# Attention scores over four row groups of 32, and the query/key roots as one GpSimd power

## What was changed

The keys are written by ScalarE in two copies, one for each head of a pair (the scale and bias are zeroed for the other head's rows). A score matmul then uses 32 rows of the array (two heads) and 256 columns, eight of them per tile, the four row groups into four banks; both halves of a tile's heads are one step. The scores of a head thus lie in another order, `head_at`. The roots are one `pow` on GpSimd over 128 x 32, and the statistics of the row norm, the exponentials and the context are moved in the lists.

```diff
-            def diagonals(t):
-                pool.wait_ge(s("k_t_ready"), 2 * (t + 1))
-                for g in range(G):
-                    reuse(pool, "scores_ready", G * t + (g + 1 - G))
-                    pool.tensor_tensor(k_diag[:, g, :, :], k_t[:, g, :].unsqueeze(1).broadcast_to([P, HG, P]),
-                                       head_mask[:, :].unsqueeze(2).broadcast_to([P, HG, P]), ALU.mult).then_inc(s("k_diag_ready"), 1)
+            def root_qk(t):
+                pool.wait_ge(s("qk_var_ready"), t + 1)
+                reuse(pool, "qkn_ready", t)
+                pool.tensor_tensor(root[:, :], qk_var[:, :], minus_half[:, :], ALU.pow).then_inc(s("root_ready"), 1)
 ...
             def attention(t):                                   # GpSimd
-                if there(t + 1):
-                    diagonals(t + 1)
+                if there(t + 2):
+                    root_qk(t + 2)
                 if there(t - 1):
                     rstd_x1(t - 1)
 ...
             def take_qk(t):                                     # ScalarE
                 act.wait_ge(s("qk_t_ps"), t + 1)
-                reuse(act, "k_diag_ready", G * t)
-                act.activation(k_t[:, :, 0:MAIN], tk[:, :, 0:MAIN], ACT.Identity, scale=wb[:, 2:3], bias=wb[:, 3:4]).then_inc(s("k_t_ready"), 1)
-                act.activation(k_t[:, :, MAIN:P], tk[:, :, MAIN:P], ACT.Identity, scale=wb[:, 4:5], bias=wb[:, 5:6]).then_inc(s("k_t_ready"), 1)
-                reuse(act, "scores_ready", G * t)
+                if at(t, 0):
+                    act.wait_ge(s("wb_k_ready"), 1)
+                reuse(act, "scores_ready", t)
+                for a in range(2):
+                    act.activation(k2[:, :, a, 0:MAIN], tk[:, :, 0:MAIN], ACT.Identity, scale=wb_k[:, a, 0:1], bias=wb_k[:, a, 1:2]).then_inc(s("k2_ready"), 1)
+                    act.activation(k2[:, :, a, MAIN:P], tk[:, :, MAIN:P], ACT.Identity, scale=wb_k[:, a, 2:3], bias=wb_k[:, a, 3:4]).then_inc(s("k2_ready"), 1)
                 act.activation(q_t[:, :, :], tq, ACT.Identity, scale=wb[:, 0:1], bias=wb[:, 1:2]).then_inc(s("q_t_ready"), 1)
 ...
             def attention(t):                                   # ScalarE
                 if there(t - 1):
                     take_ctx(t - 1)
-                if there(t):
-                    exps(t, 1)
                 if there(t + 1):
                     take_qk(t + 1)
 ...
                     norm_x1(t - 1)
                 if there(t + 1):
                     exps(t + 1, 0)
+                    exps(t + 1, 1)
                 if there(t - 1) and not at(t, B):
                     take_xn1(t - 1)
 ...
             def var_qk(t, meanwhile):                           # VectorE
-                link(dve.tensor_scalar(qk_var[:, :], qk_ss[:, :], 1.0 / HD, EPS_QK, ALU.mult, ALU.add), lambda: meanwhile(0))
-                link(dve.tensor_scalar(qk_bits[:, :], qk_var[:, :].bitcast(i32), 1, None, ALU.arith_shift_right))
-                link(dve.tensor_scalar(root[:, :].bitcast(i32), qk_bits[:, :], -1.0, float(0x5F3759DF), ALU.mult, ALU.add), lambda: meanwhile(1))
-                for i in range(3):
-                    link(dve.scalar_tensor_tensor(root_sq[:, :], root[:, :], -0.5, root[:, :], ALU.mult, ALU.mult))
-                    if i == 0:
-                        meanwhile(2)
-                    link(dve.tensor_tensor(root_err[:, :], root_sq[:, :], qk_var[:, :], ALU.mult))
-                    link(dve.scalar_tensor_tensor(root[:, :], root_err[:, :], 1.5, root[:, :], ALU.add, ALU.mult))
+                reuse(dve, "root_ready", t)
+                dve.tensor_scalar(qk_var[:, :], qk_ss[:, :], 1.0 / HD, EPS_QK, ALU.mult, ALU.add).then_inc(s("qk_var_ready"), 1)
+                meanwhile(0)
             def norm_qk(t):
+                dve.wait_ge(s("root_ready"), t + 1)
 ...
-            def softmax_shift(t, g):
+            def softmax_shift(t, g, meanwhile):
-                dve.wait_ge(s("scores_ready"), G * t + g + 1)
+                dve.wait_ge(s("scores_ready"), t + 1)
                 for side, c0, c1 in sides:
                     last = dve.tensor_reduce(smax[:, side, hs], sc[:, :, c0:c1], X, ALU.max)
                 link(last)
+                meanwhile(g + 1)
 ...
-                if there(t + 2):                                # VectorE, attention(t)
-                    var_qk(t + 2, lambda part: stats_x1(t - 1, part) if there(t - 1) else None)
-                    norm_qk(t + 2)
+                stats = lambda part: stats_x1(t - 1, part) if there(t - 1) and there(t + 2) else None
+                if there(t + 2):
+                    var_qk(t + 2, stats)
 ...
                 if there(t + 1):
-                    softmax_shift(t + 1, 0)
+                    softmax_shift(t + 1, 0, stats)
+                if there(t + 2):
+                    norm_qk(t + 2)
+                if there(t + 1):
+                    softmax_shift(t + 1, 1, stats)
                 if there(t):
                     take_context(t)
-                if there(t + 1):
-                    softmax_shift(t + 1, 1)
 ...
-            def scores(t, g):                                   # TensorE
+            def scores(t):
                 pe.wait_ge(s("q_t_ready"), t + 1)
+                pe.wait_ge(s("k2_ready"), 4 * (t + 1))
-                pe.wait_ge(s("k_diag_ready"), G * t + g + 1)
-                reuse(pe, "prob_t_ready", G * t + (g + 1 - G))
-                for half in range(2):
-                    last = mm(bank[4 + 2 * g + half], q_t[:, g, :],
-                              k_diag[:, g, half * HG // 2:(half + 1) * HG // 2, :].rearrange("p h c -> p (h c)"), start=True, stop=True)
+                reuse(pe, "prob_t_ready", G * t)
+                for g in range(G):
+                    for r in range(RG):
+                        rows = slice(32 * r, 32 * (r + 1))
+                        last = mm(bank[4 + r][:, g * 2 * P:(g + 1) * 2 * P], q_t[rows, g, :], k2[rows, g, :, :].rearrange("p a c -> p (a c)"),
+                                  start=True, stop=True)
                 last.then_inc(s("scores_ready"), 1)
 ...
                 if there(t + 1):                                # TensorE, attention(t)
-                    scores(t + 1, 0)
+                    scores(t + 1)
 ...
-                if there(t + 1):
-                    scores(t + 1, 1)
                 if there(t):
                     turn_ctx(t)
```

More of the change, by code:

```diff
@@ L78, in gated_xattn_peer_kernel @@
         iota_row = sb("iota_row", [P, P], bf16)
-        minus_half = sb("minus_half", [P, B])
+        minus_half = sb("minus_half", [P, 2 * H])
         bqk = sb("bqk", [P, 2 * D])
@@ L83, in gated_xattn_peer_kernel @@
         wb = sb("wb", [P, 6])
+        parity = sb("parity", [P, 2])
+        wb_k = sb("wb_k", [P, 2, 4])
         bo_t = sb("bo_t", [P, D])
@@ L108, in mask_area @@
             return area[:, i * PAIRS * P // 2:(i + 1) * PAIRS * P // 2].bitcast(bf16).rearrange("p (a b) -> p a b", a=a)
-        k_diag = heads_area(0, H).rearrange("p (g h) c -> p g h c", g=G)
+        RG = P // 32
+        k2 = area[:, 0:2 * G * P].rearrange("p (g a c) -> p g a c", g=G, a=2)
+        place = [(r, g, a) for r in range(RG) for g in range(G) for a in range(2)]
+        head_at = [g * HG + 2 * r + a for r, g, a in place]
         shifted = heads_area(1, H)
@@ L126, in gated_xattn_peer_kernel @@
         q_t = area2[:, 3584:3840].rearrange("p (g c) -> p g c", g=G)
-        k_t = area2[:, 3840:4096].rearrange("p (g c) -> p g c", g=G)
         wret_sb = area4[:, 0:1024].rearrange("p (c n) -> p c n", n=P)
@@ L141, in gated_xattn_peer_kernel @@
         qk_var = sb("qk_var", [P, 2 * H])
-        qk_bits = sb("qk_bits", [P, 2 * H], i32)
         root = sb("root", [P, 2 * H])
-        root_sq = sb("root_sq", [P, 2 * H])
-        root_err = sb("root_err", [P, 2 * H])
         smax = sb("smax", [P, 2, H])
@@ L352, in _ @@
                                     base=0, pattern=[[-HD, HG]], channel_multiplier=1))
-            link(pool.affine_select(out=head_mask[:, :], in_=head_mask[:, :], compare_op=ALU.is_ge, fill=0.0,
-                                    base=HD - 1, pattern=[[HD, HG]], channel_multiplier=-1))
+            pool.affine_select(out=head_mask[:, :], in_=head_mask[:, :], compare_op=ALU.is_ge, fill=0.0,
+                               base=HD - 1, pattern=[[HD, HG]], channel_multiplier=-1).then_inc(s("head_mask_ready"), 1)
             link(pool.memset(side_mask[:, :], 1.0))
@@ L650, in _ @@
             dve.wait_ge(s("side_mask_ready"), 1)
+            dve.wait_ge(s("head_mask_ready"), 1)
+            link(dve.tensor_reduce(parity[:, :], head_mask[:, :].rearrange("p (r a) -> p a r", a=2), X, ALU.add))
+            dve.wait_ge(s("wb_in"), 16)
+            dve.tensor_tensor(wb_k[:, :, :], wb[:, 2:6].unsqueeze(1).broadcast_to([P, 2, 4]), parity[:, :].unsqueeze(2).broadcast_to([P, 2, 4]),
+                              ALU.mult).then_inc(s("wb_k_ready"), 1)
```

(8 more changed lines are left out.)

## The program it belongs to

```python
q = _ln((x @ Wq + bq).reshape(b, s1, H, HD), qn_w, qn_b)      # H = 16 heads, HD = 16
k = _ln(kv[..., :HD], kn_w, kn_b)
k_dca = _ln(kv_dca[:, :, 0], kn_dca_w, kn_dca_b)
ctx     = softmax(q @ k.T     * SCALE) @ v                     # 112 main keys
ctx_dca = softmax(q @ k_dca.T * SCALE) @ v_dca                 # 16 extra keys
x = x + tanh(g_xattn) * ((ctx + ctx_dca) @ Wo + bo)
# _ln: (t - mean) * rsqrt(var + 1e-6) * w + b over the 16 elements of a head
```

## The kernel as it stood

| what | value |
|---|---|
| time, median of 3 runs | 439.84 us (437.22 to 442.46) |
| the profiled execution, its time and its span | 441.93 us, 440.2 us |
| busy over the span: PE, VectorE, ScalarE, GpSimd | 374.6, 351.5, 212.8, 51.4 us |
| chain of waits, share: VectorE, PE | 39%, 35% |
| first L663 to last L663 (8 tiles) | 17.9 to 125.4 us |
| score matmuls L961, 128x512, x64 (two records each) | 37.9 us, 727 ns each |
| key diagonals L386 on GpSimd, 128x1024, x16 | 30.0 us, 1895 ns each |
| exponentials L442, 128x1024, x16 | 16.9 us, 1057 ns each |
| Newton steps of one tile, L674 to the last L681 | 113.52 to 117.60 us |

### Profiler output for the unedited kernel

The page is one execution under the profiler, slowest core; times in us unless marked ns, Lnnn a source line. Parts: engine busy times, 40 slices in busy tenths (PEclk is TensorE's granted clock), DMA queues, the critical chain, the costliest instruction groups (busy, mean ns, idle before and its releaser), DMA issues.

```text
span 440.2 us, 12418 instructions
## 1 busy us (share of the span) xinstructions
PE 374.6 (85%) x4765; PEld 314.2 (71%) x4780; DVE 351.5 (80%) x1179; ACT 212.8 (48%) x452; POOL 51.4 (12%) x57
## 2 busy tenths in 40 slices
PE   0839898989988997846799999899999999993996
PEld 0625666757766685826789799798898898882985
DVE  3798789779778335688987988989989989988770
ACT  1203452463463471462674764764764746744510
POOL 2453321430430400000000000000000000000000
PEclk9976989998998898886899999999999999998889
DMA  7205306000000000040500500500403205005000
GB/s 230 73 23 163 113 1 209 19 13 5 18 0 1 0 1 1 2 191 4 194 3 2 205 4 1 204 0 21 183 0 115 89 0 199 5 0 205 5 13 13
DMA packets 14659, 27.88 MB, mean 63 GB/s; under 512 B 4770, under 2 KB 12964, under 8 KB 13476
## 3 DMA queue, kind: packets, MB, share of 16 engines
q1 hardware_dynamic: 14628, 27.46, 17.9%
HBM read 26.28 MB, written 1.18 MB: 62 GB/s over the span
## 4 chain that ended last, share of the span: by engine, by line
DVE 39%; PE 35%; issue 14%; ACT 6%; DMA 3%; POOL 1%; DVEq 1%; SPq 1%; ACTq 0%; POOLq 0%
PE wide L1152 9%; PE wide L1133 6%; DVE wt_hi L877 6%; PE wide L961 4%; PE bank L978 3%; DVE qk_bits L674 3%; DVE pick L786 2%; DVE area L842 2%; DVE z_k L853 2%; DVE area L852 2%; DVE side_i L812 2%; PE bank L1133 2%; PE bank L1080 2%; PE bank L1161 2%; PE bank L926 2%
## 5 line engine op out<-in xcount | busy, mean ns | idle before, releaser
L1161 PE MATMUL bank<-up_sb,area 128*128 128x256 f32 x256 | 57.2, 382 | 0.7 <-ACT area L562 0.7
L1161 PEld LDWEIGHTS bank<-up_sb,area 128*128 128x128 f32 x256 | 48.0, 190 | 7.0 <-ACT area L562 0.8
L1152 PEld LDWEIGHTS wide<-wt_hi,area 128*128 128x128 bf16 x1536 | 40.5, 97 | 13.0 <-DVE wt_hi L877 8.0
L1152 PE MATMUL wide<-wt_hi,area 128*128 128x32 bf16 x1536 | 41.4, 178 | 8.4 <-DVE wt_hi L877 8.4
L523 ACT ACTIVATE area<-wide 128x512 bf16<-128x512 f32 x72 | 41.1, 600 | 9.0 <-PE wide L1101 6.9
L842 DVE TENSOR_TENSOR area<-lo_hi_k,iota_row 128x2048 bf16<-128x2048 bf16 x32 | 38.8, 1220 | 1.3 <-issue 1.3
L386 POOL TENSOR_TENSOR area<-area,head_mask 128x1024 f32<-128x1024 f32 x16 | 30.0, 1895 | 78.4 <-ACT area L434 78.4
L961 PE MATMUL wide<-area 128*128 128x512 f32 x64 | 37.9, 727 | 0.8 <-POOL area L386 0.5
L442 ACT ACTIVATE area<-area 128x1024 f32<-128x1024 f32 x16 | 16.9, 1057 | 43.2 <-DVE area L697 43.2
L1133 PE MATMUL wide<-area 128*128 128x32 bf16 x1152 | 31.7, 177 | 5.7 <-DVE area L827 5.5
L1133 PEld LDWEIGHTS wide<-area 128*128 128x128 bf16 x1152 | 30.3, 96 | 6.1 <-DVE area L827 5.8
(11 more groups left out here) (159 smaller groups left out, 736.7 us busy)
## 6 DMA issues: line engine op xcount, KB each, us to landing
area<-lo_scratch SPq DMA_DIRECT2D x8, 2048.0 KB, 7.3
up_sb<-up SPq DMA_DIRECT2D x1, 2048.0 KB, 9.2
x<-x SPq DMA_DIRECT2D x1, 1024.0 KB, 7.0
area<-x_t SPq DMA_DIRECT2D x8, 128.0 KB, 2.0
wup_sb<-w_up_t SPq DMA_DIRECT2D x1, 1024.0 KB, 5.1
down_sb<-down_t SPq DMA_DIRECT2D x1, 1024.0 KB, 5.0
out<-y_out SPq DMA_DIRECT2D x8, 128.0 KB, 6.8
area<-w_kv SPq DMA_DIRECT2D x1, 512.0 KB, 3.9
```

Source lines behind the costliest of these rows:

```text
L1152: last = mm(bank[scatter_bank[q]][:, j * 2 * EC:(j + 1) * 2 * EC], pick_k[:, pair, :], wt_hi[:, part, pair, :], start=part == 0, stop=part ...
L1161: last = mm(bank[2][:, 0:D], wt_e[:, c, :], up_sb[:, c, :], start=c == 0, stop=c == EC - 1)
```

## Forecast, written ahead of the run

The attention round was taken as bound by the context's transpose waiting for ScalarE's copy L464: 3.4 us more in about five rounds, 17 us, plus 5 at the start, minus 4 in the last rounds, +18 us: 458 us, between 444 and 474.

## On the chip

The kernel now needs 7.9% more time.

The changed kernel takes 473.87 us (median; 472.43 to 475.19) against 438.68 us for the kernel before: 1.0787 times as long, 95% interval 1.0704 to 1.087.

A forecast was written before the change was run, and what follows sets the result against it.

The forecast's parts named there:

- The chain through ScalarE's list: Attention round: row's norm at 13.9 us, then both exponentials, 2.1 us, before L464, which moves to 16.4; round becomes 19.7 us.
- The power's length: GpSimd roots in the attention round: an estimated 5.4 us for 32 columns, delaying the query/key norm to 10.4 us.
- Side by side row groups: TensorE's attention scores: if the four row groups run side by side, they shrink from about 3.8 us per tile to some 1.1.
- The clock: TensorE: a lower clock from more idling would push the total further up; no size was given.
- The last rounds: End of the attention stage: the last rounds, without powers or diagonals, give back about 4 us.
- The start: Start of the kernel: loses about 5 us, as the first powers stand behind GpSimd's other work.

## Review

### Why the prediction was right in its mechanism and too low in its size

The kernel took 473.9 us, where 458 was forecast: at the very upper end of the stated range (444 to 474), with nearly twice the loss that was added up. The main cause of the 35 us (473.9 against 438.7) is a pair of things, each of which hides behind the other. The change moved the row's variance behind the second maximum, and put the second exponential beside the first ahead of the copy of the normed row, so the context's transpose, behind which TensorE starts the next round, waits for all of them. And TensorE's clock falls to 1.2 GHz in every round: in four of the five as the scores or the context matmuls behind them run, until the end of the next projections or later. With the lists reordered, so that this copy stands ahead of the exponentials and the context ahead of the second softmax half, the kernel took 465.8 us, with only extra matmuls in TensorE's idle stretches 467.6 us, with both 439.7 us, 1.0003 of the kernel before. All three kept the GpSimd power and the row groups, so neither of these as such made the loss, though the first power makes the start longer. The extra matmuls were 25 a round where they stood alone and 10 where they stood with the order; in the one case they had a longer idle stretch to fill.

- **The chain through ScalarE's list: right.** The prediction said that both exponentials would stand between the row's norm and the copy that frees the bank, and that this copy would end the round. In the trace the transpose at 126.13 us waited for that copy (1.56 us idle), with the two exponentials (1.99 us) right before it and the row's norm at 123.23 before those.
- **The power's length: right, but not its price.** Extrapolated from one and seven columns, 5.4 us; measured 5.44 us. The prediction had it push the query and key norm 0.9 us later. In one of the five rounds it ended as the first softmax half did (119.81 and 119.79 us); in the other four the norm waited 0.47 to 0.64 us for it. That is no more than the Newton steps cost in its place: with them back on VectorE the five rounds took 103.9 us instead of 104.6, and only the start was shorter, by 4.5 us.
- **Side by side row groups: right.** About 1.1 us was estimated for the scores; at full clock they take 1.15 us, where the two halves took 3.86 us before (1.98 and 1.88). The Trainium skill, page "TensorEngine Tiling (Array Packing)", section "Theoretical Speedup", gives up to four times for a small dimension of at most 32; the trace agrees, with 3.4 times. It saves little here, since the scores now wait for both halves of the evacuation.
- **The clock: the step that failed.** The sum took full clock; a lower one was named only as a push further up. Over the five rounds it was 0.66 instead of 0.96. At 1.2 GHz the stretch from the transpose to the next query bias (VectorE's first step on a tile) took 4.29 us where 2.9 were put in, and that is what makes the round 20.9 us instead of the predicted 19.7: with extra matmuls alone, in a round at full clock, this stretch took 2.90 us and the round 19.5. Slow scores added nothing: in the round where they took 1.67 us, and in that at full clock, where they took 1.15, the query and key norm began 10.3 us after the query bias (10.4 were predicted). The context matmuls, 7.04 us instead of 3.65, are what keeps the round long once the lists are in order (20.2 us a round at a clock of 0.66).
- **The last rounds: wrong sign.** The prediction gave back 4 us after five longer rounds. The sixth is a full one too: 19.05 us, where it took 15.25. The two after it lost 1.0 us each; in the first of them the context matmuls ran 5.70 us, most of it at the low clock, and VectorE waited 0.5 us for them. Together 5.8 us more, ten off the forecast.
- **The start: close.** 5 us were predicted, 3.2 measured. The first power stands behind GpSimd's other work and ran from 29.22 to 34.67 us.

By terms, 3.2 + 24.6 + 5.8 = 33.6 us were measured where 5 + 17 - 4 = 18 were forecast. The 1.2 us that each of five rounds went beyond 19.7 and the last rounds make up most of the difference. With extra matmuls alone, the round at full clock throughout took 19.5 us: the chain was sized right, the clock was not in it.

What stays open is why the clock falls here. Before the change VectorE made TensorE wait about as long (1.68 us before a transpose), and the clock of its five rounds was 0.96. After it there are two such gaps in most rounds, 1.24 and 1.56 us, and each score matmul uses a quarter of the array's rows. Filling the gaps brought the clock back to 0.96 with the lists in order, but only to 0.86 without. Whether the short matmuls have a part in it was not separated. Gaps are not the whole of it: in the kernel with moved lists and extra matmuls the clock fell at 61, 78 and 95.5 us, while its records show TensorE busy without a gap from 50 to 110 us.

### What to carry to other kernels

When a change moves entries between the lists of in-order engines, follow for each moved entry who stands behind it: here an exponential ahead of a copy of 0.36 us held TensorE's next round. Two chains that end within 1 us of each other hide each other: repairing one won 8 us, the other 6, both 34. A faster matmul pays only if what it waits for comes sooner, and TensorE's clock, which here came back when the idle stretches were filled, belongs in the sum.

### What the runs showed of the hardware

- **The clock has two levels, and it fell although TensorE's pauses were short.** Stretches within a round show 1.00 or 0.50 and nothing in between but where they hold a change (0.78). The Trainium skill, page "TensorE: Matmul & The Clock Gate", Part 1, says that the gate has just these two states, set by how busy the engine has lately been; the trace agrees on the states. I had not expected the clock to stand at half for two thirds of the time with pauses like these: with the lists in order and no extra matmuls, no pause of TensorE in the five rounds was longer than 1.8 us, and the mean clock was 0.66.
- **The Newton steps were cheaper than their rows said, because GpSimd held one of them.** In the trace of before, the shift of 128x32 integers took 1.60 us and ended at 115.12 us, when GpSimd's masked product ended (115.09); without that product beside it, it took 0.16 us. The median of the eight tiles was 1.60 us before and 0.165 us with the Newton steps back in the changed kernel. The timelines of before (VectorE, GpSimd) and of the kernel with the Newton steps back:

```profile
113.52 1.60 DVE L674 TENSOR_SCALAR qk_bits<-qk_var 128x32 int32<-128x32 int32 x1
```

```profile
111.34 3.75 POOL L386 TENSOR_TENSOR area<-area,head_mask 128x1024 f32<-128x1024 f32 x2 [10.48 <-ACT area L434]
```

```profile
109.45 0.16 DVE L679 TENSOR_SCALAR qk_bits<-qk_var 128x32 int32<-128x32 int32 x1
```

So the steps of one tile are 2.4 us (109.45 to 111.86), and 1.4 us of the 4.1 that the prediction counted belonged to the diagonals. The Trainium skill, page "GPSIMD Engine Reference", section "Specifications", says that GpSimd shares SBUF interfaces with VectorE and that some VectorE instructions contend with it; this row agrees, tenfold for this one instruction.
- **A power on GpSimd is long:** 0.556, 1.494 and 5.44 us for 1, 7 and 32 columns, 0.156 us a column.
